# Cross attention: the last four value blocks are made in heads 10 to 12, next to the value products of head 12 that read them

## The chip, the cores and the metric

The kernel runs on the eight cores of one Trainium2 chip, one batch element on each core, with no traffic between the cores. The metric is the device time of one execution, taken from the slowest core, in microseconds (us); lower is better. A core has five engines that run on their own and meet through semaphores: TensorE (PE, its weight loads are listed as PEld), VectorE (DVE), ScalarE (ACT), GpSimd (POOL), and SyncE (SP), which here only issues DMAs.

## The reference, cut to what matters

One layer of a perceiver: `x` (128 tokens of width 512 for each batch element) gets cross attention to a context of 2048 tokens, then a segment attention, then attention with gated experts and a feed forward. The change touches only the cross attention:

```python
q = _split_heads(query @ Wq + bq, b)      # query: layernorm(x), 128 x 512, 16 heads of 32
k = _split_heads(key @ Wk + bk, b)        # key = value = ctx_1024[b], 2048 x 512
v = _split_heads(value @ Wv + bv, b)
logits = einsum('bhqd,bhkd->bhqk', q, k) / sqrt(32)
logits = where(key_padding_mask, logits, -inf)
out = einsum('bhqk,bhkd->bhqd', softmax(logits), v)
x = x + out.reshape(b, -1, 512) @ Wo + bo
```

## The kernel before, in words

**Data.** The 16 heads lie in four groups of four (G = 4, HG = 4). The 2048 context tokens are cut into four blocks of 512 (KC = 4). Keys and values of a group are made block by block from the context, which stays in the SBUF as two bf16 halves, high and low (`ctxT`). The same memory (`stream.context`) later receives the first four 1 MB pieces of the weights of the following stages.

**One order for all engines.** `cross_order()` writes out a list of items, and each engine goes through the whole list and issues its own part of each item. An item has a kind, a head or group, and a block. The order of this list is therefore the program order of every engine at once.

**The main loop** has 64 steps, `KC * h + k` for head h and block k. In a step PE makes one block of scores for a later head ("score", L630, read by the row maximum on DVE, L791), the transposed logits of the present head ("turn", L642, read by two exponentials on ACT, L743 and L745), and one block of the product of probabilities and values ("values", L658), two steps behind the turn. The low half of the probabilities is made on POOL (L604), in the last four heads for odd blocks on DVE (L804, L805). "peak" and "lanes" carry the row maximum back to PE, "gather" (L825 to L827) divides a finished head by its sum. Heads 0 to 9 score two heads ahead, one block in each step; in heads 10 and 11 each step scores two blocks (of heads 12 to 15), and from head 12 on no step scores. HURRY is 10.

**The fills.** 23 blocks of keys and values of groups 1 to 3 are made between the attention products (`fill`). Number n starts in step 2n (its half, "k_half" or "v_half", 24 matmuls of 128 columns or 6 of 512), its second half follows in step 2n + 1 ("k" or "v", the same work), and in step 2n + 2 ACT and DVE take it out of the PSUM ("k_split", L768 and L815; "v_split", L771 and L819). The last four, values of group 3, thus stand in steps 38 to 45, and no step after 45 has a fill. Head 12, the first that reads values of group 3, starts with step 48, its value products with step 50.

**Keys to their lanes.** When the second and the fourth key block of a group are split, SP issues 12 copies of 64 KB within the SBUF ("ship", L547), three for each of the four heads of the group. The scores of heads 12 to 15 wait for those of group 3. After the last of these SP issues the loads of `wo` and of the tables, and then, once the last value block is finished in the PSUM, the first four pieces of the weight stream ("ahead", L172).

**PSUM.** Scores have two banks, turn, lanes and heads three, fills two ("P"), the value product one ("O"). The sum of the output product ("out", L712, fp32) takes the next P bank, in step 50.

Of the kernel before, what the change touches and what calls it, by code (L numbers as in the profile page):

```python
# [25 lines left out]
KC = SK // BLOCK  # L26
# [236 lines left out]
def cross_order():  # L263


    fill = [(what, g, k) for g in range(1, G) for what in "kv" for k in range(KC)][1:]

    def project(what, n, part):
        yield what + "_half", n, part
        yield what, n, part  # L270
        yield from split(what, n, part)

    def split(what, n, part):
        yield what + "_split", n, part
        if what == "k" and part % 2:
            yield "ship", n, part // 2

    yield "weight", 0, 0
    yield "context", 0, 0
    yield "context", 0, 1  # L280
    yield "norm", 0, 0
    yield "context", 1, 0
    yield "context", 1, 1
    yield from project("k", 0, 0)
    yield "latents", 0, 0
    yield "context", 2, 0
    yield "context", 2, 1
    yield from project("k", 0, 1)
    yield "context", 3, 0
    yield "context", 3, 1  # L290
    yield from project("k", 0, 2)
    yield "weight", 2, 0
    yield from project("k", 0, 3)
    yield "masked", 0, 0
    yield "queries", 0, 0
    yield "weight", 1, 0
    yield from project("v", 0, 0)
    yield "weight", 3, 0
    yield from project("v", 0, 1)
    yield "score", 0, 0  # L300
    yield "score", 0, 1
    yield from project("v", 0, 2)
    yield "score", 0, 2
    yield "score", 0, 3
    yield "peak", 0, 0
    yield from project("v", 0, 3)
    yield "lanes", 0, 0
    yield "score", 1, 0
    yield "score", 1, 1
    yield "k_half", 1, 0  # L310
    yield "k", 1, 0
    yield "score", 1, 2
    yield "score", 1, 3
    yield from split("k", 1, 0)
    yield "peak", 1, 0
    for h in range(H):
        for k in range(4):
            if h < HURRY:
                yield "score", h + 2, k
            elif h < HURRY + 2:  # L320
                yield "score", 2 * h + 2 - HURRY + k // 2, 2 * k % KC
            if not k % 2 and 0 < (n := 2 * h + k // 2) <= len(fill):
                yield from split(*fill[n - 1])
            yield "turn", h, k
            if h or k:
                yield "low", h - (k == 0), (k - 1) % KC
            if k == 1 and h <= HURRY:
                yield "lanes", h + 1, 0
            elif k % 2 and HURRY <= h < H:
                if (n := 2 * h + 1 - HURRY + k // 2) < H:  # L330
                    yield "lanes", n, 0
            if HURRY <= h < HURRY + 2:
                yield "score", 2 * h + 2 - HURRY + k // 2, 2 * k % KC + 1
                if k % 2:
                    yield "peak", 2 * h + 2 - HURRY + k // 2, 0
            elif k == 3 and h < HURRY:
                yield "peak", h + 2, 0
            if k == 2 and 0 <= (g := h - HG * (G - 1)) < G - 1:

                yield "out", g, 0  # L340
            n, second = divmod(KC * h + k, 2)
            if n < len(fill):
                what, *which = fill[n]
                yield (what, *which) if second else (what + "_half", *which)
            if k >= 2:
                yield "values", h, k - 2
            elif h:
                yield "values", h - 1, k + 2
                if k == 1:
                    yield "gather", h - 1, 0  # L350
            if k == 1 and h == 3:
                yield "queries", 1, 0
            if k == 3 and h and h % HG == 0:
                yield "heads", h // HG - 1, 0
    yield "low", H - 1, KC - 1
    yield "values", H - 1, 2
    yield "values", H - 1, 3
    yield "gather", H - 1, 0
    yield "ahead", 0, 0
    yield "heads", G - 1, 0  # L360
    yield "out", G - 1, 0
# [6 lines left out]
class Schedule:  # L368
# [3 lines left out]
    def __init__(self, sem):  # L372
        self.items = list(cross_order())
        self.use, self.high_n, self.drain_n = {}, {}, {}
        count = {}

        def next_of(*key):
            count[key] = count.get(key, 0) + 1
            return count[key]

        for kind, a, k in self.items:
            pool = "O" if kind == "values" and k == 0 else "P" if (kind, a) == ("out", 0) else POOL_OF.get(kind)
            if pool is None:
                continue
            i = self.use[kind, a, k] = next_of("use", pool) - 1
            by = "act" if kind in ("latents", "heads", "lanes", "turn") else "dve"
            self.drain_n[pool, i] = (by, next_of("drain", pool, by))
            if kind in ("k", "v"):
                self.high_n[kind, a, k] = next_of("high", pool)
        self.low_n = {}  # L390
        for a in range(H):
            for k in range(KC):
                self.low_n[a, k] = (low_by(a, k), next_of("low", low_by(a, k)))
        self.sem_low = {by: sem(f"low_by_{by}") for by in ("dve", "pool")}
        self.sem_full = {p: sem(f"{p}_full") for p in "STPO"}
        self.sem_high = {"P": sem("P_high")}
        self.sem_drained = {(p, by): sem(f"{p}_drained_by_{by}") for p in "STPO" for by in ("act", "dve")}
# [1118 lines left out]
```

## Time and profile before

| | us |
|---|---|
| median of 3 runs (lowest to highest) | 370.43 (368.28 to 389.69) |
| the profiled execution | 371.61 |
| span of its slowest core, core 7 | 369.8 |
| spans of the other cores | 363.6 to 369.3 |
| mean granted TensorE clock, core 7 | 0.966 of full speed |

The profile is of one execution; its times are counted from the first instruction of the core. "Busy" is the time that an engine had an instruction under way; matmuls overlap, so one of 128 columns is listed with 220 ns although the next follows after 55 ns. What a matmul costs is read from the distance of starts. In the view by stretch (rows 2 and 8 to 10 below) a line has the stretch, its length, the busy us of PE, PEld, DVE, ACT and POOL (each with its number of instructions), the granted clock as a share of 2.4 GHz, the DMA share and GB/s. In a timeline a line has start and duration in us, engine, line and operation, and "x" counts merged instructions. In the view of a tile a line has durations in ns (least, median, most) and first and last start.

### The profile page before, as it was taken

The page shows a single profiled execution, that of the slowest core. Times are in us where ns is not written, and L with a number is a line of the kernel's source. Part 1 is how long each engine was busy: PE and PEld are TensorE (multiplying, and loading weights), DVE is VectorE, ACT ScalarE, POOL GpSimd, SP SyncE. Part 2 cuts the span into 40 slices and gives each one's busy share as a digit, 9 for nine tenths or more (in the row PEclk, how much of TensorE's full clock was granted, in tenths as well). Part 3 has the DMA queues.
Part 4 walks back from the last instruction along what each step waited for, and adds up shares of the span by engine and source line. Part 5 has one row for each costly group of instructions (what it writes and reads, how often), then busy time and mean ns, then how long its engine had stood idle before and what let it go on. Part 6 is the DMA issues. An engine that isn't in the chain of part 4 may idle for free.

```text
span 369.8 us, 7380 instructions; the slowest of 8 cores (363.6 to 369.8 us)
## 1 busy us (share of the span) xinstructions
PE 329.1 (89%) x2958; PEld 223.8 (61%) x2958; DVE 237.2 (64%) x395; ACT 200.4 (54%) x309; POOL 182.2 (49%) x118
## 2 busy tenths in 40 slices
PE   6577399999999999876699989999999997997993
PEld 5226384797589568754496744654555554554982
DVE  0673536655665668976313369655988999676753
ACT  2563215776767776698043424660777767674600
POOL 6022602564555655455117710890489999765001
PEclk9699879999999999999689999999999999999999
DMA  6999900430142034799299999986999999930000
GB/s 138 302 211 245 179 10 2 95 81 6 40 101 52 2 74 101 189 175 364 80 309 294 345 331 341 340 306 242 306 319 350 329 337 342 344 135 3 3 2 28
DMA packets 17220, 68.89 MB, mean 186 GB/s; under 512 B 4684, under 2 KB 4876, under 8 KB 10786
## 3 DMA queue, kind: packets, MB, share of 16 engines
q1 hardware_dynamic: 16658, 68.13, 61.3%
q8 instruction: 24, 0.39, 0.4%
q0 software_dynamic: 528, 0.28, 0.4%
q14 instruction: 10, 0.08, 0.1%
HBM read 61.37 MB, written 0.26 MB: 167 GB/s over the span
## 4 chain that ended last, share of the span: by engine, by line
PE 38%; DVE 7%; POOL 2%; issue 2%; ACT 1%; DVEq 0%
PE ma_psV L224 6%; PE sa_bank L224 4%; DVE halves L196 3%; PE ma_psY L53 2%; PE ma_psY L54 2%; PE ma_psY L55 2%; PE ma_quad L244 2%; PE ff_bank L224 2%; PE ma_psV L54 2%; PE ma_psV L55 2%; PE ma_psV L53 2%; PE ff_bank L53 1%; PE ff_bank L55 1%; PE ff_bank L54 1%; POOL halves L196 1%
## 5 line engine op out<-in xcount | busy, mean ns | idle before, releaser
L604 POOL TENSOR_TENSOR xa_pT<-xa_probs,xa_pT 128x512 bf16<-128x512 f32 x55 | 64.4, 1170 | 66.4 <-ACT xa_pT L745 66.4
L196 POOL TENSOR_TENSOR halves<-raw,halves 128x2048 bf16<-128x2048 f32 x13 | 63.5, 4894 | 32.4 <-ACT halves L184 32.4
L791 DVE TENSOR_REDUCE xa_row_max<-xa_psS 128x1 f32<-128x512 f32 x64 | 43.0, 686 | 21.0 <-PE xa_psS L630 21.0
L184 ACT CAST halves<-raw 128x2048 bf16<-128x2048 f32 x25 | 47.4, 1904 | 16.6 <-PE ma_psV L55 9.5
L743 ACT ACTIVATE xa_probs<-xa_psT 128x512 f32<-128x512 f32 x64 | 38.1, 598 | 24.7 <-PE xa_psT L642 23.7
L53 PE MATMUL xa_psP<-halves,context 128*128 128x128 bf16 x256 | 46.6, 225 | 0.0
L55 PE MATMUL xa_psP<-halves,context 128*128 128x128 bf16 x256 | 46.5, 225 | 0.0
L54 PE MATMUL xa_psP<-halves,context 128*128 128x128 bf16 x256 | 46.5, 225 | 0.0
L196 POOL TENSOR_TENSOR halves<-context,halves 128x2048 bf16<-128x2048 f32 x7 | 34.1, 4896 | 22.1 <-DVE ma_pT L1252 18.0
L745 ACT ACTIVATE xa_pT<-xa_psT 128x512 bf16<-128x512 f32 x60 | 35.6, 594 | 0.0
L196 DVE TENSOR_TENSOR halves<-raw,halves 128x2048 bf16<-128x2048 f32 x12 | 32.4, 2703 | 1.6 <-ACT halves L184 1.6
L53 PE MATMUL xa_psP<-context,halves 128*128 128x512 bf16 x64 | 25.0, 391 | 9.2 <-DVE context L785 9.2
L630 PE MATMUL xa_psS<-xa_k_lanes,xa_q_lanes 97*128 97x512 bf16 x64 | 24.1, 387 | 7.4 <-DMA xa_q_lanes<-xa_q_lo 5.8
L658 PEld LDWEIGHTS xa_psO<-xa_v_parts,xa_pT 128*128 128x128 bf16 x512 | 21.4, 98 | 14.0 <-DVE xa_o_tokens L827 3.3
L658 PE MATMUL xa_psO<-xa_v_parts,xa_pT 128*128 128x65 bf16 (+1 forms) x512 | 24.9, 187 | 5.4 <-DVE xa_pT L805 2.2
L54 PEld LDWEIGHTS xa_psP<-halves,context 128*128 128x128 bf16 x256 | 25.9, 101 | 1.1 <-issue 0.3
L53 PEld LDWEIGHTS xa_psP<-halves,context 128*128 128x128 bf16 x256 | 25.9, 101 | 0.4 <-issue 0.2
L53 PE MATMUL ma_psY<-halves,ma_gatedT 128*128 128x512 bf16 x64 | 24.3, 380 | 1.9 <-DVE ma_gatedT L1290 1.9
L55 PEld LDWEIGHTS xa_psP<-halves,context 128*128 128x128 bf16 x256 | 25.8, 101 | 0.0
L54 PE MATMUL xa_psP<-context,halves 128*128 128x512 bf16 x64 | 25.0, 390 | 0.0
L55 PE MATMUL xa_psP<-context,halves 128*128 128x512 bf16 x64 | 25.0, 390 | 0.0
L642 PE MATMUL xa_psT<-xa_q_lanes,xa_k_lanes 99*128 99x128 bf16 x256 | 24.8, 219 | 0.0
(238 smaller groups left out, 738.2 us busy)
## 6 DMA issues: line engine op xcount, KB each, us to landing
raw<-in_stream SPq DMA_DIRECT2D x32, 1024.0 KB, 15.3
context<-in_stream SPq DMA_DIRECT2D x16, 1024.0 KB, 15.4
xa_k_lanes<-xa_k_hi SPq DMA_DIRECT2D x64, 64.0 KB, 2.0
xa_k_lanes<-in_ctx SPq DMA_DIRECT2D x4, 512.0 KB, 9.8
xa_v_parts<-in_ctx SPq DMA_DIRECT2D x4, 512.0 KB, 12.4
xa_k_lanes<-xa_k_lo SPq DMA_DIRECT2D x32, 64.0 KB, 2.2
xa_wqo<-in_xattn_wq SPq DMA_DIRECT2D x1, 1024.0 KB, 19.0
xa_wqo<-in_xattn_wo SPq DMA_DIRECT2D x1, 1024.0 KB, 8.6
```

The source lines that it names most:

```text
L53: nc.tensor.matmul(out, left_hi[c], right_hi[c], start=(first and c == 0), stop=False)
L54: nc.tensor.matmul(out, left_hi[c], right_lo[c], start=False, stop=False)
L55: ins = nc.tensor.matmul(out, left_lo[c], right_hi[c], start=False, stop=(last and c == n - 1))
L184: (self.nc.scalar.copy(hi, raw) if by == "act" else self.nc.gpsimd.tensor_scalar(hi, raw, 1.0, None, ALU.mult)).then_inc(self.high_done, 1)
L196: engine.tensor_tensor(lo, self.raw[i % self.slots], hi, ALU.subtract).then_inc(self.low_done[by], 1)
L224: ins = nc.tensor.matmul(out, left[c], right[c], start=(first and c == 0), stop=(last and c == len(left) - 1))
L604: nc.gpsimd.tensor_tensor(block_of(1, k), probs[:, k, :], block_of(0, k), ALU.subtract).then_inc(s.sem_low["pool"], 1)
L642: ins = nc.tensor.matmul(out[:, i * P:(i + 1) * P], k_lanes[0:LANES, a % (2 * HG), kt * P:(kt + 1) * P], q_lanes[0:LANES, a, :], start=Tru ...
L658: ins = nc.tensor.matmul(to, left, right, start=(first and m == 0), stop=(last and m == 1))
L743: ins = nc.scalar.activation(probs[:, k, :], src, ACT.Exp, scale=DH ** -0.5)
L745: ins = nc.scalar.activation(block_of(0, k), src, ACT.Exp, scale=DH ** -0.5)
L791: nc.vector.tensor_reduce(row_max[:, a % 2, k:k + 1], src, AX.X, ALU.max).then_inc(s.sem_drained["S", "dve"], 1)
```

## The change

The fill list stays, the starts of its last four members move, and each member now runs by the step in which it starts: half in that step, second half one step later, split two steps later. The four starts are 42, 45, 47 and 49 in place of 38, 40, 42 and 44. So steps 38, 39, 40, 41 and 44 lose half a value block each, steps 46 to 50 gain half a one each, and steps 42, 43 and 45 keep one. Within a step the fill now stands ahead of "out" (this matters in step 50 alone, where both occur).

```diff
     fill = [(what, g, k) for g in range(1, G) for what in "kv" for k in range(KC)][1:]
+    begin = [2 * n for n in range(len(fill) - KC)] + [42, 45, 47, 49]
+
+    def filling(step, part):
+
+        return [fill[n] for n, at in enumerate(begin) if at + part == step]
...
-            if not k % 2 and 0 < (n := 2 * h + k // 2) <= len(fill):
-                yield from split(*fill[n - 1])
+            for which in filling(KC * h + k, 2):
+                yield from split(*which)
             yield "turn", h, k
...
+            for what, *which in filling(KC * h + k, 0):
+                yield (what + "_half", *which)
+            for which in filling(KC * h + k, 1):
+                yield which
             if k == 2 and 0 <= (g := h - HG * (G - 1)) < G - 1:
 
                 yield "out", g, 0
-            n, second = divmod(KC * h + k, 2)
-            if n < len(fill):
-                what, *which = fill[n]
-                yield (what, *which) if second else (what + "_half", *which)
             if k >= 2:
                 yield "values", h, k - 2
```

## Rows read from the trace of the kernel before

**Rows 1.** The page: busy tenths of PE in 40 slices of 9.24 us.
```profile
PE   6577399999999999876699989999999997997993
```
**Rows 2.** Busy time by stretch, core 7: steps 41 to 46, and 47 to 51.
```profile
142.60:157.02 14.42, 13.33 (x219) 11.18 (x215) 13.09 (x31) 9.09 (x19) 7.37 (x7) 1.00 0.66 158
157.02:162.40 5.38, 4.16 (x66) 2.88 (x65) 4.10 (x11) 5.26 (x12) 3.05 (x4) 1.00 0.96 140
```
**Rows 3.** Timeline of PE: the first matmul of steps 38, 41, 46 and 52.
```profile
136.35 0.38 PE L630 MATMUL xa_psS<-xa_k_lanes,xa_q_lanes 97*128 97x512 bf16 x1
...
142.60 0.38 PE L630 MATMUL xa_psS<-xa_k_lanes,xa_q_lanes 97*128 97x512 bf16 x1
...
154.37 0.38 PE L630 MATMUL xa_psS<-xa_k_lanes,xa_q_lanes 97*128 97x512 bf16 x1
...
161.95 0.40 PE L642 MATMUL xa_psT<-xa_q_lanes,xa_k_lanes 99*128 99x128 bf16 x4
```
**Rows 4.** Timeline of PE: step 39 and the start of 40; parts of 48 to 50.
```profile
138.36 0.38 PE L630 MATMUL xa_psS<-xa_k_lanes,xa_q_lanes 97*128 97x512 bf16 x1
...
138.80 0.22 PE L53 MATMUL xa_psP<-halves,context 128*128 128x128 bf16 x1
...
140.37 0.38 PE L630 MATMUL xa_psS<-xa_k_lanes,xa_q_lanes 97*128 97x512 bf16 x1
...
158.24 0.38 PE L658 MATMUL xa_psO<-xa_v_parts,xa_pT 128*128 128x65 bf16 x8
158.47 0.38 PE L642 MATMUL xa_psT<-xa_q_lanes,xa_k_lanes 99*128 99x128 bf16 x4
...
160.02 1.08 PE L712 MATMUL xa_psP<-xa_wqo,xa_oT 128*128 128x512 f32 x2
```
**Rows 5.** Timeline of SP: the copy at 140.15 is the last of head 12.
```profile
140.15 1.19 SPq L547 DMA_DIRECT2D xa_k_lanes<-xa_k_hi  x2
```
**Rows 6.** Tile xa_k_lanes, 125 to 165 us: the copies of group 3 on SP.
```profile
L547 SPq DMA_DIRECT2D xa_k_lanes<-xa_k_hi x16: 507/575/1616, 130.5 to 146.3; - x16
...
DMA to landing us min/median/max: 1.9/2.0/3.2
```
**Rows 7.** Timeline of DVE: three row maxima and a peak's start; a gather up to the next.
```profile
147.33 1.87 DVE L791 TENSOR_REDUCE xa_row_max<-xa_psS 128x1 f32<-128x512 f32 x3
149.24 0.16 DVE L794 TENSOR_REDUCE xa_neg_max<-xa_row_max 128x1 f32<-128x4 f32 x1
...
154.98 0.15 DVE L825 RECIPROCAL xa_inv_sum<-xa_psO 128x1 f32<-128x1 f32 x1
...
155.63 0.68 DVE L791 TENSOR_REDUCE xa_row_max<-xa_psS 128x1 f32<-128x512 f32 x1
```
**Rows 8.** Three stretches of core 7, columns as in rows 2.
```profile
27.00:32.00 5.00, 1.65 (x8) 0.68 (x8) 3.28 (x4) 1.30 (x2) 1.57 (x3) 1.00 0.97 312
...
170.00:174.00 4.00, 2.42 (x54) 1.88 (x51) 2.53 (x7) 3.62 (x8) 2.50 (x2) 0.99 1.00 414
174.00:176.00 2.00, 1.22 (x20) 0.83 (x17) 1.79 (x4) 0.70 (x2) 0.00 (x0) 0.50 0.76 315
```
**Rows 9.** The same on core 1, behind its fall in steps 47 to 49.
```profile
155.40:162.00 6.60, 5.90 (x61) 4.24 (x60) 3.49 (x10) 5.06 (x12) 2.89 (x3) 0.50 1.01 275
```
**Rows 10.** The same on core 3.
```profile
157.10:160.50 3.40, 3.40 (x30) 2.18 (x30) 1.87 (x5) 2.24 (x5) 2.18 (x2) 0.50 1.00 166
```
**Rows 11.** Tile context on SP, 150 to 180 us: the first four weight pieces, core 7.
```profile
L172 SPq DMA_DIRECT2D context<-in_stream x4: 438/1898/3600, 157.3 to 164.1; - x4
...
DMA to landing us min/median/max: 14.1/14.7/16.1
```
**Rows 12.** Line 834, the last addition of the cross attention, core 7.
```profile
L834 DVE TENSOR_TENSOR x_tokens<-x_tokens,xa_psP x1: 689/689/689, 180.5 to 180.5; 128x512 f32<-128x512 f32 x1
```
**Rows 13.** Core 1: its copies of group 3 and its line 834.
```profile
L547 SPq DMA_DIRECT2D xa_k_lanes<-xa_k_hi x16: 507/575/1211, 127.1 to 142.5; - x16
...
L834 DVE TENSOR_TENSOR x_tokens<-x_tokens,xa_psP x1: 686/686/686, 178.3 to 178.3; 128x512 f32<-128x512 f32 x1
```

## The prediction

> **What bounds the kernel now.** I read the page's slices first: in the cross attention PE is busy 90% or more up to about 148 us and 60 to 80% from there to 185 us [rows 1]. Then I cut this end into stretches by step. In steps 41 to 46 PE is busy 13.3 of 14.4 us, with DVE close behind at 13.1; in steps 47 to 51 PE has 4.2 of 5.4 and ACT 5.3 [rows 2]. So up to step 46 a step lasts about as long as its matmuls, and from 47 on PE has room. Everything after the cross attention starts only when it ends, and none of that is touched, so what the change does to step 52 and later moves the end of the kernel by the same amount. The question is whether half blocks taken out of five early steps save more than they cost in five late ones. PE starts step 38 at 136.35, step 41 at 142.60, step 46 at 154.37, step 52 at 161.95 [rows 3].
>
> **Prices.** On PE [rows 4]: score and turn together 0.44 us (138.36 to 138.80); from the fill's first matmul to the next step 1.57 us, of which the value product is 0.23 (158.24 to 158.47), so a half block is 1.33 us. A step without fill costs PE 0.67 us, one with two scores 0.90. "out" is 1.1 us. On DVE [rows 7]: a row maximum 0.62 us and, of the same size, a split; a peak with two followers, three small instructions of 0.16 and their gaps, 0.57; a gather 0.65 (154.98 to 155.63).
>
> **Part 1, steps 38 to 40 lose three half blocks (4.0 us of PE).** Without them PE needs 0.67 + 0.67 + 0.90 = 2.25 us for the three steps, plus some 0.55 in step 38 for the gather of head 8 that frees the O bank, and 0.5 in step 40 for the score bank: 3.3 us, so it would stand at step 41 at about 139.65. But the first score of step 41 is that of head 12 over the second half of the keys, and it waits for copies which SP issues one after another. The last copy of head 12 is issued at 140.15 [rows 5] and lands 2.0 us later: 142.15. This row of copies begins at 130.5, hangs on key blocks that do not move, and takes SP some 0.6 us each [rows 6], so it can't run ahead. Step 41 thus starts at 142.2 to 142.3 and not at 142.60: of 4.0 us taken out, 0.35 comes back. The copies of heads 13 to 15 follow up to 146.3, the last ones landing at 148.3 and read in step 47; they will be early enough.
>
> **Part 2, steps 41 to 45: two half blocks fewer (41 and 44), 2.67 us.** These steps make two scores each. Per head DVE has 8 row maxima, 2 peaks, 1 gather and 1 or 2 splits, 4.9 + 1.1 + 0.65 + 0.6 to 1.2 = 7.3 to 7.9 us in four steps that last 9.4 before (11.77 for five). With two score banks PE has to wait for DVE as soon as it is faster: followed step by step with these prices, 0.2 us in step 42, 0.2 in 43 and 0.3 in 45. Of the 2.67 us 1.9 are left. Step 46 would start 0.35 + 1.9 = 2.25 us early, at 152.1.
>
> **Part 3, steps 46 to 50 gain five half blocks, 6.65 us.** Before, steps 46 to 51 take 161.95 - 154.37 = 7.6 us, in which PE's own work is 0.90 + 0.96 (a "lanes" more) + 0.46 + 0.52 (turn and values, no score) + 1.6 (with "out") + 0.56 (with a "heads") = 5.0 us. So 2.6 us of room is there, and 4.05 us are not hidden. Step 52 starts 4.05 - 2.25 = 1.8 us late. ACT and DVE are not in the way: a cast and a split of 0.6 us each in every second of steps that are now 1.8 to 2.9 us long. The P bank of each block is split two steps before it is wanted again, also for "out", which now follows the last half block on PE in step 50 with its 1.1 us.
>
> **Part 4, steps 52 to 63.** Their work is unchanged. Part of the lateness is taken up, because before, the value product of block 3 of head 12 waited for its low half on DVE anyway; I take 0.4 us back (between 0, and 0.8 if that wait were all slack). **Sum by work alone: +1.4 us.**
>
> **Part 5, PE's clock.** The new wait makes a hole: PE has nothing to do from 139.65 to 142.25, and around it, from 136.4 to 143.3, only the work of three and a half steps without fill, some 3.2 us in 6.9. What lies ahead of a fall of the clock here? On core 7 it goes to 1.2 GHz (0.50) at 174, after four microseconds in which PE was busy 2.4 us, spread out [rows 8]. Core 1 falls at 155.4 [rows 9] and core 3 at 157.1 [rows 10], both in their steps 47 to 50, which on core 7 are busy 4.2 of 5.4 us [rows 2]. Against it: 27 to 32 us with 1.65 busy of 5 us was survived at 2.4 GHz [rows 8]. The hole is emptier than the stretches ahead of those falls, so I take a fall at 141 to 144 as the likelier course. Its length was 3.4 us on core 3 and 6.6 us on core 1. In steps 42 to 45, 3.4 us at half clock lose 1.7 us of work, of which the waits for DVE of part 2 give back 0.5: +1.2. With 6.6 us it is 3.3 less 0.3: +3.0. And since the clock falls again near 174 while the tail then is 2.6 us later, more of it runs at 1.2 GHz: +0.2.
>
> On the same hole the Trainium skill speaks the other way ("TensorE: Matmul & The Clock Gate", HAM oscillation): there it is one long gap between groups of matmuls that lets the clock fall, and the gap it names is longer than this one. By it the sum would stay at +1.4 us. The trace agrees for 27 to 32 us and not for 170 to 174, where no gap was that long.
>
> **Part 6, the first weight pieces.** They are issued once the last value block is in the PSUM: from 157.3 to 164.1 before, landing 14.7 us after their issue [rows 11]; now from about 163. The first would land at 178 and, if SP is as slow again, the last at 163 + 6.8 + 14.7 = 184.5. The next stage starts right after the last addition of the cross attention (180.5 [rows 12], plus 2.8) and reads them one by one over more than ten microseconds. Cost taken: 0; at most 1.5 us, the rest of the last piece pushing the next transfers back.
>
> **Sum:** 1.4 + 1.2 + 0.2 = +2.8 us. The profiled execution would go from 371.61 us (its span is 369.8) to 374.4. It lies 1.2 us over the median of the runs; on the median it is 370.43 + 2.8 = 373.2 us.
>
> **Rivals.**
> (a) The hole does not bring the clock down (27 to 32 us speaks for it, and the skill's rule stands beside it): +1.4, 371.8 us.
> (b) The clock stays low for as long as on core 1, or falls a second time: 1.4 + 3.0 + 0.3 = +4.7, 375.1 us. Core 1 speaks for it; that PE is dense right after the hole speaks against.
> (c) Not slower: step 41 is not held until 142.2. The deciding point is the landing of head 12's last copy: from 140.7 on the 1.5 us gained cancel the +1.4, and there is no hole. Besides, half blocks in steps 46 to 50 keep PE dense where core 1 lost the clock; from first copy to last addition core 1 took 51.2 us and core 7 50.0 [rows 6, 12, 13], so a fall there costs about 1.2, and where the slowest core is one with such a fall, some 0.8 of it is given back: 1.4 - 1.5 - 0.8 = -0.9, 369.5 us. The unbroken row of copies speaks against it: they can hardly land earlier.
> (d) The change gives nothing in steps 41 to 45 beyond 0.9 us, because DVE (13.1 of 14.4 us busy) is the true bound there: +2.4 without and +3.8 with a fall of the clock, 372.8 to 374.2. This is the forecast with one term smaller, and I count it there.
>
> **How the numbers follow.** Forecast with (d): 0.42, its own range 372 to 374.5. (a) 0.25. (b) 0.17. (c) 0.12. Something else, late weights among them: 0.04. The range of 8 in 10 takes in (a), (b) and the upper half of (c), each with the terms' bounds: 369.8 to 376.3. 2% is 7.4 us, about what a measurement of this kernel can tell from no change. No case reaches it on the fast side (all the work removed early is 6.65 us and comes back later), and on the slow side only (b) with late weights and a slow tail would: faster 0.02, same 0.91, slower 0.07.
>
> **What would show it.** In the new trace the first score of step 41 follows a DMA into xa_k_lanes, within 0.5 us of 12.1 us after SP's first copy of group 3; before it PE is idle for over 2 us, and behind it the clock is at 0.50 for some us. Steps 42 and 43 last 2.2 us or more each, steps 46 to 49 about 2, with PE over 90% busy. Cores like 1 and 3 keep their clock in steps 47 to 50. L834 starts 51.4 us (no fall) to 54 us after SP's first copy, against 50.0. The prediction is wrong if PE does not wait for keys, or if, with its fills in steps 46 to 50, it comes to step 52 no later than before.

## The result and the profile after

The changed kernel takes 373.18 us in the median of its runs, the kernel before 369.35 in the same measurement; the ratio of their runs is 1.0102, 95% interval 1.0080 to 1.0123, about 3.8 us slower. In some executions of either kernel the cores of one die run at a lower granted clock and take some per cent longer; the ratio leaves these out. The profiled execution takes 372.87 us, the span of its slowest core, now core 5, is 371.1 us. The page's slices of PE, to be held against [rows 1]:

```profile
PE   5578399999999988996899989999999997997993
```

The light slices have moved: those from 129 to 148 us read 8 and 8 now and 9 and 9 before, those from 148 to 167 us 9 and 9 now and 8 and 7 before. The cores start the main loop at times that differ by some microseconds from run to run, so below all times are counted from SP's first copy of group 3 on the same core. These are the copies and the last addition of core 5 (views of the tile xa_k_lanes and of line 839, which was line 834):

```profile
L552 SPq DMA_DIRECT2D xa_k_lanes<-xa_k_hi x16: 507/575/576, 129.0 to 144.0; - x16
...
L839 DVE TENSOR_TENSOR x_tokens<-x_tokens,xa_psP x1: 686/686/686, 181.6 to 181.6; 128x512 f32<-128x512 f32 x1
```

From 129.0 to 181.6 are 52.6 us, against 50.0 [rows 6, 12]. Over all eight cores this stretch, which I call C, took 50.4 us before (49.9 to 51.2) and takes 53.1 us now (52.2 to 54.1). What follows it is 188.9 us in the one and 189.0 in the other, in the mean of the cores: the loss lies in C, as forecast. (In this execution the changed kernel came to its first copy 2.2 us sooner in the mean, so the spans of the two profiles differ by less than C does.)

The timeline of PE on core 5, the second score of step 40, the first of steps 41, 46 and 47, and the start of step 52's turn (start, duration; in brackets the idle time ahead and what ended it):

```profile
137.72 0.39 PE L635 MATMUL xa_psS<-xa_k_lanes,xa_q_lanes 97*128 97x512 bf16 x1 [0.34 <-DVE xa_row_max L796]
...
140.55 0.38 PE L635 MATMUL xa_psS<-xa_k_lanes,xa_q_lanes 97*128 97x512 bf16 x1 [2.22 <-DMA xa_k_lanes<-xa_k_hi]
...
151.95 0.38 PE L635 MATMUL xa_psS<-xa_k_lanes,xa_q_lanes 97*128 97x512 bf16 x1
...
154.18 0.38 PE L635 MATMUL xa_psS<-xa_k_lanes,xa_q_lanes 97*128 97x512 bf16 x1
...
163.48 0.22 PE L647 MATMUL xa_psT<-xa_q_lanes,xa_k_lanes 99*128 99x128 bf16 x1
```

Step 41 waits 2.22 us for the copy of head 12's keys (2.2 to 2.8 us on the eight cores). The marks, counted from the first copy:

| turn of step | before, core 7 | after, core 5 | difference |
|---|---|---|---|
| 41 | 12.3 | 11.8 | -0.5 |
| 42 | 14.6 | 13.1 | -1.5 |
| 43 | 16.8 | 16.6 | -0.3 |
| 46 | 24.1 | 23.2 | -0.9 |
| 52 | 31.45 | 34.5 | +3.0 |
| line 834 or 839 | 50.0 | 52.6 | +2.6 |

Busy time and granted clock (columns as in rows 2): steps 38 to 40, steps 41 to 46, steps 47 to 50, then what lies around step 41, all on core 5, and last the same place on core 6.

```profile
134.87:140.55 5.68, 2.72 (x46) 1.87 (x43) 5.03 (x11) 3.78 (x7) 4.36 (x4) 1.00 0.41 95
140.55:154.18 13.63, 12.79 (x184) 10.75 (x185) 12.09 (x28) 7.92 (x17) 6.21 (x6) 0.87 0.64 162
154.18:161.66 7.48, 7.48 (x146) 7.24 (x143) 4.44 (x12) 5.92 (x12) 3.03 (x3) 1.00 0.76 169
...
139.00:141.00 2.00, 0.45 (x6) 0.36 (x7) 1.31 (x4) 0.00 (x0) 1.17 (x2) 1.00 0.49 113
141.00:144.40 3.40, 3.40 (x33) 2.69 (x31) 3.23 (x9) 2.43 (x5) 1.61 (x2) 0.53 0.47 109
```
```profile
138.00:144.60 6.60, 6.37 (x55) 5.03 (x56) 4.16 (x10) 2.43 (x5) 2.31 (x2) 0.50 0.40 89
```

In steps 38 to 40 PE is busy 2.7 of 5.7 us. The clock then falls to 1.2 GHz, on all eight cores, for about 3.4 us on six and 6.8 us on cores 0 and 6. Steps 47 to 50, which had room [rows 2], are full from end to end. No core loses the clock there any more. The first weight pieces:

```profile
L172 SPq DMA_DIRECT2D context<-in_stream x4: 328/430/1892, 161.9 to 163.2; - x4
...
DMA to landing us min/median/max: 6.8/12.0/16.5
```

They are issued from 161.9 to 163.2 and land by 180 at the latest; nobody waits for them.

### The profile page after: what moved, and what is told of

It reads as the page before. It is cut to its first block, busy times and chain, and to the rows that moved or that the text cites. A ratio compares the mean times of both kernels' runs of the same rounds, so it can differ in the third digit from the quotient of the medians.

```text
span 371.1 us, 7380 instructions; the slowest of 8 cores (363.6 to 371.1 us)
## 1 busy us (share of the span) xinstructions
PE 330.6 (89%) x2958; PEld 225.2 (61%) x2958; DVE 237.3 (64%) x395; ACT 200.2 (54%) x309; POOL 182.2 (49%) x118
## 4 chain that ended last, share of the span: by engine, by line
PE 38%; DVE 7%; POOL 2%; issue 2%; ACT 1%; DVEq 0%
PE ma_psV L224 6%; PE sa_bank L224 4%; DVE halves L196 3%; PE ma_psY L53 2%; PE ma_psY L54 2%; PE ma_psY L55 2%; PE ma_quad L244 2%; PE ff_bank L224 2%; PE ma_psV L53 2%; PE ma_psV L55 2%; PE ma_psV L54 2%; PE ff_bank L53 1%; PE ff_bank L55 1%; PE ff_bank L54 1%; POOL halves L196 1%
## 5 line engine op out<-in xcount | busy, mean ns | idle before, releaser
L184 ACT CAST halves<-raw 128x2048 bf16<-128x2048 f32 x25 | 47.4, 1903 | 16.6 <-PE ma_psV L55 9.5
```

The source lines that it names most:

```text
L184: (self.nc.scalar.copy(hi, raw) if by == "act" else self.nc.gpsimd.tensor_scalar(hi, raw, 1.0, None, ALU.mult)).then_inc(self.high_done, 1)
```

## The experiments

C is the mean over the eight cores of one profiled execution; the ratio is to the kernel before, with its 95% interval.

| run | C, us | ratio |
|---|---|---|
| before | 50.4 | |
| changed | 53.1 | 1.0102 (1.0080 to 1.0123) |
| hole_filled | 54.5 | 1.0129 (1.0071 to 1.0188) |
| hole_wide | 53.0 | 1.0040 (1.0010 to 1.0069) |
| after_one_input | 53.1 | 1.0077 (1.0040 to 1.0113) |
| late_added | 54.3 | 1.0174 (1.0118 to 1.0231) |
| after_no_copies | 51.7 | 1.0048 (1.0016 to 1.0081) |
| before_no_copies | 50.7 | 1.0048 (1.0011 to 1.0085) |
| last_two | 53.7 | 1.0133 (1.0096 to 1.0170) |
| last_one | 50.2 | 1.0005 (0.9979 to 1.0032) |
| before_one_input | 49.9 and 50.0 | 0.9952 (0.9921 to 0.9982), again 1.0010 (0.9968 to 1.0052) |
| last_one_one_input | 50.0 and 49.5 | 1.0004 (0.9965 to 1.0042), again 1.0037 (1.0005 to 1.0069) |

The ratios stem from several measurements, each with its own runs of the kernel before. The pair before_one_input shows how far such a ratio moves from one measurement to another: 0.9952 and 1.0010 for the same kernel, some 2 us apart.

### Filling the hole

```diff
+            if (n := {39: 24, 40: 16}.get(KC * h + k)):
+                yield "idle", h, n        # hole_wide: {39: 6, 40: 4}
...
+                elif kind == "idle":
+                    pe.wait_ge(*s.drained("k", G - 1, 2))
+                    for _ in range(k):    # hole_wide: the whole bank from 512 columns
+                        nc.tensor.matmul(psum["P"][s.bank("v", G - 1, 0)][:, 0:P], ctxT[0][:, 0, 0:P], ctxT[0][:, 1, 0:P], start=True, stop=True)
```

> The changed kernel, with 24 matmuls of 128 columns added in step 39 and 16 in step 40, where PE has nothing to do until the keys of head 12 land; they write a free bank and nobody reads them. Theory 1 (the hole brings the clock down, and the half clock behind it costs 1.2 us or more): the clock stays at 2.4 GHz from 134 to 145 us on all cores, and although the kernel has 2.2 us more work for PE it is faster than the changed one: 1.0 to 1.8 us over the kernel before (ratio 1.003 to 1.005), 50.4 + 1.4 = 51.8 us from SP's first copy of group 3 to the last addition of the cross attention, against 53.1 in the changed kernel (means over the cores). Rival (the clock is a side show and the late half blocks alone make the loss): no faster than the changed kernel, ratio 1.010, 53 us.

> As hole_filled, the 40 matmuls of 128 columns replaced by 10 of 512 (6 in step 39, 4 in step 40): the same time on PE with 60 PE instructions fewer (a matmul and a weight load each). In hole_filled the clock stayed up, but six cores stood still for 1.3 to 5.9 us in step 49 or 50 with nothing that the profile names. Theory (the stand comes from the number of PE instructions ahead of it, an effect of the probe): gone or under 0.5 us here, no fall of the clock before 170 us, 52.3 us from SP's first copy of group 3 to the last addition, as on cores 0 and 7 of hole_filled, ratio 1.005 to 1.008. Rival (a PE that is busy through the hole runs into this stand in any case): 53.5 us or more, ratio 1.010 or more.

The clock stayed at 2.4 GHz through the hole on all cores in both. In hole_filled the gain was lost again in a new place: six cores stand still for 1.3 to 5.9 us in step 49 or 50, here core 2 in its timeline of PE:

```profile
155.82 0.22 PE L55 MATMUL xa_psP<-halves,context 128*128 128x128 bf16 x1
161.96 0.27 PE L53 MATMUL xa_psP<-halves,context 128*128 128x128 bf16 x1 [5.92 <-issue]
```

Its two cores without a stand take 52.3 us, not the expected 51.8. In hole_wide such a stand remains on four cores, 0.8 to 2.3 us; the expectation of under 0.5 us missed, and so did the 52.3 us. The stands do not come from the added matmuls alone: with nothing added, two cores of before_no_copies stand for 1.1 and 1.9 us, two of before_one_input for 1.3 and 2.7, and three of last_one for 1.1 to 1.9. In the kernel before the longest is 0.4 us, in the changed one 0.5. Core 7 of before_one_input_2 in its timeline of PE:

```profile
167.14 0.34 PE L642 MATMUL xa_psT<-xa_q_lanes,xa_k_lanes 99*128 99x128 bf16 x3 [2.99 <-issue]
```

The ratio of hole_wide, 1.0040, is below the expected 1.005 to 1.008, and its interval lies clear of that of the changed kernel. By these two ratios the kernel is some 2.3 us faster with the clock kept up, although PE has 2 us more to do; but they stem from two measurements, and C, at 53.0 us, is no lower than in the changed kernel. The traces show a smaller gain: the four cores without a stand take 51.6 to 52.9 us, the six of the changed kernel with a short fall 52.2 to 53.9. The steps 41 to 45 of core 0 show what else holds them; the waits of PE and the busy time on core 0 of hole_wide (130.0 us its first copy):

```profile
PE xa_psS L637 <- DVE xa_row_max L802: 1.4, 4, 0.5
PE xa_psO L665 <- DVE xa_o_tokens L838: 0.6, 2, 0.4
```
```profile
140.00:144.00 4.00, 3.51 (x45) 2.34 (x43) 3.35 (x8) 2.70 (x7) 2.01 (x3) 1.00 0.47 106
144.00:148.00 4.00, 3.60 (x62) 3.02 (x60) 3.83 (x11) 1.82 (x5) 2.02 (x3) 1.00 0.34 74
```

With a full clock it needs 10.9 us from the turn of step 41 to that of 46 (11.6 to 22.5), as do all cores of both runs. The changed kernel with a short fall needs 11.4 (11.8 to 23.2), and on core 6, with a long one, 12.7 (12.3 to 25.0); core 0 needs 12.4. So a fall of 3.4 us costs 0.3 to 0.5 us here and not 1.2, one of 6.8 us costs 1.5 to 1.8 and not 3.0: PE waits for VectorE anyway.

### VectorE's wait for GpSimd

What did VectorE do in this time that my prices left out? Its timeline and GpSimd's, kernel before, core 7, at a peak:

```profile
144.34 0.16 DVE L794 TENSOR_REDUCE xa_neg_max<-xa_row_max 128x1 f32<-128x4 f32 x1
144.53 0.16 DVE L798 CAST xa_max_parts<-xa_neg_max 128x1 bf16<-128x1 f32 x1
144.72 0.85 DVE L799 TENSOR_TENSOR xa_max_parts<-xa_neg_max,xa_max_parts 128x1 bf16<-128x1 f32 x1
145.50 0.15 DVE L825 RECIPROCAL xa_inv_sum<-xa_psO 128x1 f32<-128x1 f32 x1
```
```profile
144.40 1.16 POOL L604 TENSOR_TENSOR xa_pT<-xa_probs,xa_pT 128x512 bf16<-128x512 f32 x1 [1.07 <-ACT xa_pT L745]
```

The last instruction of a peak takes 0.16 us when GpSimd is idle. Here it takes 0.85 us and ends at 145.57, GpSimd's at 145.56. This is the Trainium skill's rule in "SBUF — State Buffer", Who interferes with whom: a VectorE instruction with two inputs from the SBUF shares a port with GpSimd's reads and is shut out while a GpSimd instruction that reads the SBUF holds it, and one with at most one such input is not, as long as it does not run in one of VectorE's two-port modes. The trace agrees to 0.02 us. The three peaks of steps 41 to 46 on this core, in the view of the tile xa_max_parts:

```profile
L799 DVE TENSOR_TENSOR xa_max_parts<-xa_neg_max,xa_max_parts x3: 460/855/857, 144.7 to 154.2; 128x1 bf16<-128x1 f32 x3
```

They take 2.17 us in sum and not 0.49. The edit takes one input away:

```diff
-                    nc.vector.tensor_tensor(lo, neg_max[:, a % 2:a % 2 + 1], hi, ALU.subtract)
+                    nc.vector.tensor_scalar(lo, hi, neg_max[:, a % 2:a % 2 + 1], -1.0, ALU.subtract, ALU.mult)
```

> The changed kernel, the last instruction of peak written with one input from the SBUF and a scalar in place of two inputs (same value). In the traces it takes 0.16 us when GpSimd is idle and otherwise lasts exactly until GpSimd's running instruction ends, up to 1.0 us. Theory 1 (VectorE is what held steps 41 to 45 beyond my estimate, through this wait): the instruction takes under 0.2 us everywhere, steps 42, 43 and 45 get shorter, step 46 starts 1 to 2 us earlier and the cross attention ends 0.8 to 1.8 us earlier than in the changed kernel, ratio to the kernel before 1.002 to 1.007. Rival (the wait is hidden): step 46 and the end within 0.3 us of the changed kernel, ratio 1.010.

> The same edit on the kernel before. PE waits there for VectorE in steps 43 and 46 to 49 for about 2.2 us in sum. Theory 1: some 0.5 to 1.2 us of it go, ratio 0.996 to 0.999. Rival (ScalarE and GpSimd take over as the bound of steps 47 to 51): no change, ratio 0.999 to 1.001.

> A second measurement of before_one_input, beside the next run on one chip: in the first the ratio was 0.9952. If that is the edit's doing, it comes again at 0.995 to 0.999, and 49.1 to 49.3 us from SP's first copy to the last addition on the cores whose clock does not fall in steps 47 to 55, against 49.9 to 50.4 in the kernel before. If it was chance of the starts, the ratio is about 1.000 with the same 49.2 us in the trace.

With it, on core 0 of before_one_input, VectorE and GpSimd in the same place:

```profile
144.02 0.22 DVE L799 TENSOR_SCALAR xa_max_parts<-xa_max_parts,xa_neg_max 128x1 bf16<-128x1 bf16 x1
```
```profile
143.70 1.16 POOL L604 TENSOR_TENSOR xa_pT<-xa_probs,xa_pT 128x512 bf16<-128x512 f32 x1 [1.06 <-ACT xa_pT L745]
```

It runs in 0.22 us in the middle of GpSimd's: that the wait is this contention is shown. On all eight cores of every one-input kernel this instruction takes 0.22 us, beside GpSimd or not. In the kernel before it is worth 0.8 us: step 52 at 30.6 us after the first copy and not 31.45, C 49.1 to 49.3 us on most cores with a full clock against 49.9 to 50.4. Whether a run gets faster by it stays open: 0.9952 the first time, 1.0010 the second, with intervals that overlap. The time of a run is that of its slowest core, and in both traces core 7, with a stand of 2.7 and 3.0 us, has the longest C, 51.9 and 52.2 us. In the changed kernel the expectation missed: C is 53.1 us as without the edit, on three cores with a long fall of the clock and not two. Steps 41 to 46 take 11.2 us on core 0 (turns at 12.2 and 23.4) and not 11.4, because the clock still falls and PE at 1.2 GHz is then as slow as VectorE was. Two bounds lie side by side in these steps: taking away the clock's fall alone gives 10.9 us, taking away VectorE's wait alone 11.2. Both together were not run.

### The keys' copies left out

```diff
-                    for i in range(HG):
+                    for i in range(HG if (a, k) != (G - 1, 1) else 0):
...
-                    pe.wait_ge(k_in[k // 2][a % HG], SHIPPED * (a // HG + 1))
+                    pe.wait_ge(k_in[k // 2][a % HG], SHIPPED * (min(a // HG, G - 1 - k // 2) + 1))
```

> The changed kernel without the 12 copies that bring the second half of group 3's keys to their lanes; the scores of heads 12 to 15 read what group 1 left there and do not wait, so this part of the computation is left out. Theory 1 (the keys' landing holds step 41): no hole, step 41 starts 2.3 us earlier (9.2 us after SP's first copy of group 3 and not 11.5), no fall of the clock before 150 us, and the row maxima on VectorE limit steps 41 to 45, so that the whole is within 0.5 us of the kernel before, ratio 0.998 to 1.002. Rival (VectorE's row maxima hold step 41 anyway): step 41 no more than 0.5 us earlier and ratio 1.008 or more.

> The same left out of the kernel before, as the control: there nothing waits for these copies. Both theories: no change, ratio 0.998 to 1.002. If it is faster, the copies cost time by their traffic or by SP's queue, and the run of the changed kernel without them has to be read against this one.

The wait for a DMA is gone, but step 41 starts at 10.7 us after the first copy on all cores, against 11.4 to 12.1 in the changed kernel: only 0.7 to 1.4 us earlier (0.8 against core 5), not 2.3. The first score of step 41 on core 0 of after_no_copies:

```profile
135.30 0.39 PE L635 MATMUL xa_psS<-xa_k_lanes,xa_q_lanes 97*128 97x512 bf16 x1 [1.41 <-DVE xa_row_max L796]
```

Behind the keys' landing stands VectorE, late by the same peak (1.00 us for its last instruction on this core). The hole is 1.4 us long without the copies and the clock still falls on all cores, for 3.4 us. C is 51.7 us, 1.0 above its control, and 1.5 above the six cores of the control that have none of the two long stands; the ratio equals that of the control. The control missed its own expectation of no change: 1.0048, with an interval above 1, so the ratios can't tell what the copies are worth to the changed kernel. Neither theory had it whole: on core 5 the keys cost 0.8 us of the hole of 2.2 (in the mean of the cores 1.1 of 2.5), VectorE the rest.

### The late half blocks alone

```diff
+            if 46 <= KC * h + k <= 50:
+                yield "idle", h, 24       # 24 matmuls of 128 columns into the free P bank
```

> The kernel before, with 24 matmuls of 128 columns added in each of the steps 46 to 50, the size of the half blocks that the change puts there; nothing is taken out of the earlier steps, and nobody reads what they write. Theory 1 (2.6 us of room for 6.65 us of work): step 52 starts 4.0 us later, the end of the cross attention 3.5 us later, ratio 1.008 to 1.011; the falls of the clock at 155 to 160 us that some cores have in the kernel before are gone, the one near 174 stays. Rival (PE has room for them in these steps, whose time is set by ScalarE): at most 1.5 us, ratio under 1.004.

On core 5, without a stand, PE is busy 9.7 of 10 us in these steps:

```profile
148.00:158.00 10.00, 9.70 (x183) 9.07 (x180) 6.10 (x16) 6.29 (x14) 4.63 (x4) 1.00 0.93 165
```

Step 52 comes at 35.75 us after the first copy (31.45 before), +4.3, and C is 53.4 us, +3.3 against the 50.1 of cores without a fall before: 0.3 beside the sum on either side. The falls in steps 47 to 50 are gone. The ratio, 1.0174, is above what was expected; five cores stand for 0.2 to 1.6 us as in hole_filled, which accounts for a part of it.

### Other starts

```diff
-    begin = [2 * n for n in range(len(fill) - KC)] + [42, 45, 47, 49]
+    begin = [2 * n for n in range(len(fill) - KC)] + [38, 40, 47, 49]   # last_two
+    begin = [2 * n for n in range(len(fill) - KC)] + [38, 40, 42, 46]   # last_one
```

> The changed kernel with the starts 38, 40, 47, 49: steps 38 to 41 keep their half blocks, so PE arrives at step 41 with the keys landed; steps 42 to 45 lose four half blocks and steps 47 to 50 gain them. Theory (steps 47 to 50 can hide no more than a part of four half blocks, and steps 42 to 45 are then held by VectorE): no wait for a DMA at step 41, step 46 about 2.0 us earlier than in the kernel before, steps 47 to 50 together 3.9 us longer (8.5 against 4.6), step 52 1.9 us late, the end of the cross attention 1.0 to 1.6 us late, ratio 1.002 to 1.006. Rival (all the harm of the change comes from the hole ahead of step 41 and the clock): ratio 0.998 to 1.001.

> The changed kernel with the starts 38, 40, 42, 46: the first three blocks stay where they were, only the last one moves, from steps 44 and 45 to 46 and 47. Theory 1 (the harm is in taking work out ahead of step 41, where the keys hold PE, and in steps 48 to 50, where PE has too little room for five half blocks): no hole, no fall of the clock before 150 us, steps 44 and 45 about 0.4 us shorter each, 46 and 47 longer by 0.2 and 0.6: ratio 0.998 to 1.002. Rival (any fill next to head 12 costs its full time): step 52 is 2 us or more later than before, ratio 1.004 to 1.007.

> last_one (starts 38, 40, 42, 46) with the last instruction of peak reading one input from the SBUF. Both edits taken together: that instruction alone gave 0.9952, the starts alone 1.0005 with step 52 some 0.33 us early. If the two gains add, step 52 starts 1.1 us earlier than in the kernel before and the end comes 0.8 to 1.2 us earlier, ratio 0.994 to 0.998. If the starts gained only by easing VectorE, which the instruction eases too, it is as before_one_input, within 0.3 us in the trace.

> A second measurement of last_one_one_input, whose ratio was 1.0004 although the trace had 48.8 to 49.2 us on cores without a fall of the clock. If moving the last block adds to the edit, it is within 0.3 us of or faster than before_one_input_2, ratio 0.994 to 0.998; if it costs through the clock, it is 1.000 or more while before_one_input_2 is faster.

last_two keeps PE full up to step 41, and step 46 comes 2.0 us early as expected. But its four steps without a fill bring the clock down on every core, for 7 to 10 us. Core 3 (first copy at 122.0 us):

```profile
136.00:138.00 2.00, 1.42 (x28) 0.97 (x24) 1.90 (x6) 1.68 (x4) 1.02 (x1) 1.00 0.32 73
138.00:140.00 2.00, 1.27 (x21) 0.78 (x16) 2.00 (x5) 1.08 (x3) 1.15 (x1) 1.00 0.83 150
140.00:142.00 2.00, 1.95 (x21) 1.21 (x18) 1.90 (x7) 1.13 (x4) 1.15 (x1) 0.51 0.72 274
...
148.00:150.00 2.00, 2.00 (x20) 1.96 (x19) 1.63 (x5) 1.09 (x3) 1.09 (x1) 0.50 1.03 161
```

Steps 47 to 50 then take 9.9 to 10.9 us on the eight cores, not 8.5, C is 3.3 us longer than before, not 1.0 to 1.6, and the kernel is no faster than the one asked about. The rival, that all harm comes from the hole at step 41, is out. last_one, which keeps the clock up to step 46, equals the kernel before (1.0005); in its trace step 52 starts 0.3 us early where the clock stays up and PE does not stand. With the one-input instruction it has the shortest C of all, 48.8 to 49.5 us on most cores with a full clock, yet its runs are not faster than the kernel before, 1.0004 and 1.0037. Its longest C, 52.7 and 51.2 us, are again those of cores with a stand, of 2.4 and 1.9 us. No version was shown to beat it.

## Why the prediction was right, and where it was not

The time (373.2 forecast, 373.18 measured), the direction and the three mechanisms came out: the keys hold step 41, the clock falls behind the hole, five half blocks don't fit into the room of steps 46 to 50. Two terms were mis-sized, one up and one down, and most of the good total is that they cancel. That it came within 0.02 us is luck besides: the forecast put +2.8 us on a kernel before of 370.43, and the measurement has +3.8 us on one of 369.35.

- **Part 1**, step 41 0.35 us earlier: 0.6 on core 5, 0.0 to 0.6 on the eight cores, 0.3 in the mean. (Its sign named 12.1 us after the first copy, which is where step 41 started before; its own working gives 11.75, and 11.4 to 12.1 came.) The wait for the DMA is there on all cores. The hole is as forecast, but "the keys hold it" is only its last 0.7 to 1.4 us; without them VectorE holds step 41 for 1.4 us.
- **Part 2** failed: "of the 2.67 us 1.9 are left". With a full clock (hole_wide, core 0) steps 41 to 45 take 10.9 us and not 9.87, a gain of 0.9 against the 11.8 of before. A peak was priced at 0.57 us from its three instructions; while GpSimd is busy it takes up to 1.16 us (144.34 to 145.50 before) or more. In steps 41 to 46 of the kernel before the three waits make 1.7 of VectorE's 13.1 busy us [rows 2], which the prices left out. How much of the missing 1.0 us they are with a full clock is not shown: without them the kernel before has 0.4 us less in these steps. A gain of 0.9 is what rival (d) put down, though not its cause.
- **Part 5** failed in size: the fall came on all eight cores, right behind the hole, and costs 0.3 to 0.5 us of 3.4 and not 1.2, because VectorE is as slow as PE at 1.2 GHz there. On cores 0 and 6 it lasts 6.8 us and costs 1.5 and 1.8. The time of a run is that of its slowest core, so a long fall on any of eight counts; this is where I see the rest from the 2.6 us of core 5's trace to the 3.8 us of the runs, and hole_wide's lower ratio speaks for it, but C of hole_wide does not, and no run shows it by itself: where this last microsecond goes stays open. Rival (a) is out as to the clock, and (b) is what two cores did.
- **Part 3**, +4.05 in steps 46 to 51: from turn 46 to turn 52 it is 11.3 us against 7.4, +3.9 to +4.0. Cores with their clock low in steps 47 to 50 are gone.
- **Part 4** with the clock near 174: 0.4 taken back and 0.2 lost; measured 0.45 taken back in sum.
- **Part 6**: nothing waits for the weights, as taken.
- **Sum on core 5**: -0.5 - 0.4 + 3.95 - 0.45 = +2.6, forecast -0.35 - 1.9 + 1.2 + 4.05 - 0.2 = +2.8. Rival (c) is out: step 41 is held.

## What to carry to other kernels

Before filler work is moved from a full stretch to an emptier one, look at what the full stretch would wait for next: here the filler covered the way of the keys through a DMA and a second engine that was just as late, so taking it out gave back 0.3 of 4 us, in the mean of the cores. Filler also keeps the clock up, and four light steps were enough to bring it down for 7 to 10 us (last_two). Price an engine's small instructions at what they take while the neighbouring engine runs, and expect no gain from taking away one of two bounds that lie side by side.

## What the runs showed of the hardware that I had not expected

- The clock falls without a long gap: in last_two on core 3 after four microseconds with PE busy 2.7 of 4 us, and in after_no_copies on all eight cores behind a wait of 1.4 us. The wait ahead of step 41 was 2.2 to 2.8 us, shorter than the gap which the Trainium skill names ("TensorE: Matmul & The Clock Gate", HAM oscillation), and all eight cores fell. By that rule the clock would have stayed up; the measurement decides against it here.
- A VectorE instruction over one element for each partition, with two inputs from the SBUF, takes up to 0.86 us in the kernel before and 1.0 us in the changed one, and 0.16 us otherwise, because it waits to the very end of GpSimd's 1.16 us; with one input from the SBUF it takes 0.22 us and does not wait at all.
- PE can stand for up to 5.9 us with no wait that the profile names ("issue"). The longest came after extra matmuls were put ahead of a stretch with heavy DMA traffic (hole_filled); with fewer PE instructions it was on four cores and at most 2.3 us (hole_wide). But versions with nothing added show it too, up to 3.0 us (before_one_input_2). What causes it stays open.
